# Quantised values read as 16-bit integers, and the passes of a quantised feed-forward shared out anew over three engines

**Profiler page.** One profiled execution on the slowest core, in us unless ns is written; L12 is line 12 of the kernel. 1 busy time (PEld: TensorE's weight loads), 2 busy tenths in 40 slices (PEclk: granted clock), 3 DMA queues, 4 the chain that ended last, 5 costly groups with the idle time before them and its releaser, 6 DMA issues.

```text
span 1538.9 us, 29380 instructions
## 1 busy us (share of the span) xinstructions
PE 1306.9 (85%) x12342; PEld 591.8 (38%) x12343; DVE 649.8 (42%) x929; ACT 1026.5 (67%) x1255; POOL 143.3 (9%) x129
## 2 busy tenths in 40 slices
PE   7759999999998799421966999999999554999996
PEld 4423333333332344311832333333333242666664
DVE  4454644444344444779363313323233475222221
ACT  4549999999997233775047999999999421222221
POOL 1130000000000000000022000000000001444442
PEclk9879999999999799655987999999999756999998
DMA  7673131131120000101224000010000290222222
GB/s 268 223 247 108 56 115 57 49 119 44 55 66 12 1 1 0 45 0 63 74 82 172 2 20 26 2 44 2 2 2 2 84 359 18 42 41 47 45 44 31
DMA packets 45668, 102.72 MB, mean 67 GB/s; under 512 B 3705, under 2 KB 27897, under 8 KB 44346
## 3 DMA queue, kind: packets, MB, share of 16 engines
q1 hardware_dynamic: 37608, 89.60, 16.7%
q0 software_dynamic: 7648, 10.55, 4.3%
q10 hardware_dynamic: 290, 0.79, 0.1%
HBM read 66.58 MB, written 34.66 MB: 66 GB/s over the span
## 4 chain that ended last, share of the span: by engine, by line
PE 81%; DVE 8%; ACT 6%; DMA 2%; issue 1%; POOL 1%; DVEq 0%; POOLq 0%; SPq 0%; ACTq 0%
PE ps L682 25%; PE ps L695 23%; PE ps L854 9%; PE ps L790 6%; PE ps L871 4%; PE ps L808 3%; PE ps L568 2%; PE ps L709 2%; PE ps L611 1%; DMA arena<-stack_q 1%; PE ps L863 1%; PE ps L637 1%; DVE amax L1494 1%; DVE arena L1493 1%; PE ps L816 1%
## 5 line engine op out<-in xcount | busy, mean ns | idle before, releaser
L1048 ACT ACTIVATE streams<-ps 128x1024 f32<-128x1024 f32 x832 | 765.6, 1263 | 8.7 <-PE ps L682 8.1
L682 PE MATMUL ps<-arena 99*32 99x512 bf16 x6656 | 465.4, 383 | 13.2 <-DMA arena<-stack_q 13.0
L695 PE MATMUL ps<-streams,arena 128*32 128x512 f32 x3328 | 431.1, 594 | 1.0 <-ACT streams L1048 1.0
L682 PEld LDWEIGHTS ps<-arena 99*32 99x32 bf16 x6656 | 152.9, 96 | 420.5 <-ACT streams L1048 219.5
L854 PE MATMUL ps<-arena,streams 128*128 x312 | 141.6, 597 | 1.7 <-ACT streams L1116 1.7
L1341 DVE COPY streams<-ps 128x512 f32<-128x512 f32 x32 | 22.1, 692 | 274.9 <-PE ps L695 274.9
L695 PEld LDWEIGHTS ps<-streams,arena 128*32 128x32 f32 x3328 | 100.8, 111 | 88.3 <-ACT streams L1048 2.8
L1344 DVE RECIPROCAL streams<-streams 128x512 f32<-128x512 f32 x32 | 107.3, 3353 | 1.1
L1632 DVE TENSOR_TENSOR streams<-ps,streams 128x512 f32<-128x512 f32 x39 | 27.0, 692 | 175.5 <-ACT streams L1132 99.8
L1132 ACT ACTIVATE streams<-ps 128x512 f32<-128x512 f32 x39 | 23.3, 597 | 115.1 <-PE ps L854 115.1
L790 PE MATMUL ps<-streams 128*128 128x512 f32 x192 | 85.8, 608 | 3.0 <-ACT streams L1067 3.0
(11 more groups left out here) (239 smaller groups left out, 1188.8 us busy)
## 6 DMA issues: line engine op xcount, KB each, us to landing
arena<-stack_q SPq DMA_DIRECT2D x8, 1584.0 KB
arena<-stack_k SPq DMA_DIRECT2D x8, 1287.0 KB
stage<-in_mask_Bx1xSxS_if SPq DMA_DIRECT2D x16, 400.5 KB, 3.2
stage<-in_mask_Bx1xSxS_if SPq DMA_DIRECT2D x16, 400.0 KB, 3.1
stack_q<-w_ffn SPq DMA_DIRECT2D x8, 768.0 KB, 4.2
stack_q<-w_ffn SPq DMA_DIRECT2D x8, 512.0 KB, 4.9
arena<-in_w_down SPq DMA_DIRECT2D x1, 4096.0 KB, 32.4
stack_k<-w_ffn SPq DMA_DIRECT2D x4, 624.0 KB, 3.2
```

Source lines behind the costliest of these rows:

```text
L682: last = mm(ps[32 * c:32 * c + 32, 2 * b + i, :], k_stack[0:STACK + NPART, blk, h, at:at + 32], q_ring[0:STACK + NPART, qb % 2, h, :], sta ...
L695: last = mm(ps[32 * i:32 * i + 32, 6 + g % 2, :], v_aug[:, k, g // 2 * 4 + i, g % 2 * DK:g % 2 * DK + 32], ring[:, (2 * t + i // 2) % RING ...
L1048: nc.scalar.activation(ring[:, n % RING, :], ps[:, 2 * (n % 3):2 * (n % 3) + 2, :].rearrange("p b n -> p (b n)"), ACT.Exp, scale=DK ** -0. ...
```

**Timings so far.**

| | before |
|---|---|
| median time of 3 runs (lowest to highest) | 1540.79 us (1540.34 to 1541.67) |
| profiled execution: own time | 1540.94 us |
| its span in the profile | 1538.9 us |
| TensorE matmul busy | 1306.9 us (85%) |
| VectorE busy | 649.8 us (42%) |
| ScalarE busy | 1026.5 us (67%) |
| POOL busy | 143.3 us (9%) |
| 617 to 685 us: TensorE, VectorE, ScalarE busy | 25.1, 51.8, 53.2 of 68 us |
| 685 to 722 us: the same | 1.9, 34.1, 25.4 of 37 us |
| 722 to 770 us: the same | 43.7, 20.8, 0.0 of 48 us |

**Reference program.**

```python
def act_qdq(x):
    qmax = 2.0 ** (ACT_BITS - 1) - 1.0            # 16 bits
    scale = jnp.maximum(jnp.max(jnp.abs(x)) / qmax, 1e-12)
    return jnp.clip(jnp.round(x / scale), -qmax - 1.0, qmax) * scale

def fixed_qdq_u16(x):
    scale = 1.0 / 65536.0
    return jnp.clip(jnp.round(x / scale), 0.0, 65535.0) * scale
...
x = act_qdq(x)
up = act_qdq(x @ lpbq_dequant(w_up).T)
gate = act_qdq(x @ lpbq_dequant(w_gate).T)
sig = fixed_qdq_u16(jax.nn.sigmoid(gate))
gate = act_qdq(gate * sig)
o = act_qdq(gate * up)
return o @ lpbq_dequant(w_down).T
```

**Change tried.** A rounded value is left as the sum with `MAGIC`, in float32. Its low 16 bits are then the rounded integer, and `codes` reads them as int16 (or uint16 for the sigmoid), with a step of two 16-bit elements. So the passes that subtract `MAGIC` and multiply with the scale are gone for `up`, `gate` and the gated product; the scale is put into the sigmoid's `scale` operand and into the next scale (`spread_product`). The clip of the rounded sigmoid is done by POOL. The odd rows of `gate` are quantised by ScalarE, the even ones by VectorE. `up` is quantised after the sigmoid loop, one row there and five in the next loop. The values are copied one row later. The last quantisation goes by tiles of 128 tokens in place of blocks of 512.

```diff
+        def codes(t, kind=I16):
+            return t.bitcast(kind).rearrange("p (n two) -> p n two", two=2)[:, :, 0]
...
 
             split_shift(0)
+            for r in range(RC):
+                pool.wait_ge(sem("sigmoid_rounded"), r + 1)
+                nc.gpsimd.tensor_scalar(sig[r % 2], sig[r % 2], MAGIC + U16 - 1, MAGIC, ALU.min, ALU.max).then_inc(sem("sigmoid_clipped"), 1)
...
 
                 for tb in range(QB):
-                    pe.wait_ge(sem("o_quantised"), tb + 1)
                     for k in range(TB):
+                        pe.wait_ge(sem("o_quantised"), tb * TB + k + 1)
...
 
-                def whole(t, q):
-                    step(nc.scalar.activation(t, t, ACT.Identity, scale=qscale[:, q, 1:2], bias=magic[:, 0:1]))
-                    step(nc.scalar.activation(t, t, ACT.Identity, bias=magic[:, 1:2]))
...
+                def whole(t, q):
+                    return nc.scalar.activation(t, t, ACT.Identity, scale=qscale[:, q, 1:2], bias=magic[:, 0:1])
                 for r in range(RC):
-                    act.wait_ge(sem("gate_quantised"), r + 1)
+                    if r % 2:
+                        step(whole(gate[:, r, :], 2))
+                    else:
+                        act.wait_ge(sem("gate_quantised"), r // 2 + 1)
                     if r >= 2:
                         act.wait_ge(sem("gated"), r - 1)
-                    nc.scalar.activation(sig[r % 2], gate[:, r, :], ACT.Sigmoid).then_inc(sem("sigmoid_done"), 1)
+                    nc.scalar.activation(sig[r % 2], codes(gate[:, r, :]), ACT.Sigmoid, scale=qscale[:, 2, 0:1]).then_inc(sem("sigmoid_done"), 1)
                     act.wait_ge(sem("sigmoid_done"), r + 1)
                     nc.scalar.activation(sig[r % 2], sig[r % 2], ACT.Identity, scale=U16, bias=magic[:, 0:1]).then_inc(sem("sigmoid_rounded"), 1)
-                    whole(up[:, r, :], 1)
-                    values1(3 * r, min(3 * r + 3, KT))
-                act.sem_inc(sem("up_quantised"), 1)
+                    if r:
+                        values1(3 * r - 3, min(3 * r, KT))
+                whole(up[:, 0, :], 1).then_inc(sem("up_quantised"), 1)
                 act.wait_ge(sem("gated_scaled"), 1)
-                for r in range(2, RC):
-                    whole(gate[:, r, :], 3)
-                    nc.scalar.activation(gate[:, r, :], gate[:, r, :], ACT.Copy, scale=qscale[:, 3, 0:1]).then_inc(sem("gated_quantised"), 1)
+                for r in range(1, RC):
+                    whole(gate[:, r, :], 3).then_inc(sem("gated_quantised"), 1)
+                    whole(up[:, r, :], 1).then_inc(sem("up_quantised"), 1)
...
 
+            def spread_product(tag, first, second, q):
+                step(v.tensor_reduce(amax1[:, 1:2], amax[:, 0, 0:RC], AX.X, ALU.max))
+                v.tensor_scalar(amax1[:, 0:1], amax1[:, 1:2], first, second, ALU.mult, ALU.mult).then_inc(sem("amax_made"), 1)
+                spread_max(tag, 1, q)
+                step(v.tensor_scalar(qscale[:, q, 1:2], qscale[:, q, 1:2], first, second, ALU.mult, ALU.mult))
...
-                quantise_gate(0)
+                whole(gate[:, 0, :], gate[:, 0, :], 2).then_inc(sem("gate_quantised"), 1)
                 for r in range(RC):
-                    if r + 1 < RC:
-                        quantise_gate(r + 1)
-                    dve.wait_ge(sem("sigmoid_rounded"), r + 1)
-                    step(v.tensor_scalar(sig[r % 2], sig[r % 2], MAGIC, U16 - 1, ALU.subtract, ALU.min))
-                    dve.wait_ge(sem("gate_quantised"), r + 1)
-                    v.scalar_tensor_tensor(gate[:, r, :], sig[r % 2], 1.0 / U16, gate[:, r, :], ALU.mult, ALU.mult).then_inc(sem("gated"), 1)
+                    if r % 2 and r + 1 < RC:
+                        whole(gate[:, r + 1, :], gate[:, r + 1, :], 2).then_inc(sem("gate_quantised"), 1)
+                    dve.wait_ge(sem("gate_quantised"), r // 2 + 1)
+                    dve.wait_ge(sem("sigmoid_clipped"), r + 1)
+                    v.tensor_tensor(gate[:, r, :], codes(gate[:, r, :]), codes(sig[r % 2], U16_INT), ALU.mult).then_inc(sem("gated"), 1)
                     dve.wait_ge(sem("gated"), r + 1)
...
+                spread_product("g", qscale[:, 2, 0:1], 1.0 / U16, 3)
                 dve.sem_inc(sem("gated_scaled"), 1)
-                for r in range(2):
-                    step(whole(gate[:, r, :], gate[:, r, :], 3))
-                    step(back(gate[:, r, :], gate[:, r, :], 3))
+                step(whole(gate[:, 0, :], gate[:, 0, :], 3))
                 for r in range(RC):
...
-                    step(v.scalar_tensor_tensor(gate[:, r, :], up[:, r, :], qscale[:, 1, 0:1], gate[:, r, :], ALU.mult, ALU.mult))
+                    step(v.tensor_tensor(gate[:, r, :], codes(gate[:, r, :]), codes(up[:, r, :]), ALU.mult))
...
-                def quantise_o(tb):
-                    o = gate[:, :, QW * tb:QW * tb + QW]
+                def quantise_o(t):
+                    o = gate[:, :, P * t:P * t + P]
                     step(whole(o, o, 4))
                     back(o, o, 4).then_inc(sem("o_quantised"), 1)
                 quantise_o(0)
...
+                quantise_o(1)
+                for t in range(T):
+                    if t + 2 < T:
+                        quantise_o(t + 2)
+                    dve.wait_ge(sem("ffn0_down"), t + 1)
+                    v.tensor_tensor(x_res[:, t, :], x_res[:, t, :], ps[:, t % 4, 0:D], ALU.add).then_inc(sem("ffn0_done"), 1)
```

More of the change, by code:

```diff
@@ L14 @@
 I32 = mybir.dt.int32
+I16 = mybir.dt.int16
+U16_INT = mybir.dt.uint16
 ALU = mybir.AluOpType
@@ L1423, in back @@
                 return v.tensor_scalar(dst, src, MAGIC, qscale[:, q, 0:1], ALU.subtract, ALU.mult)
-            def row(t, r):
-                return t[:, ds(r, 1), :].rearrange("p a n -> p (a n)")
+            def spread_product(tag, first, second, q):
[3 more added lines that the diff above has]
+                step(v.tensor_scalar(qscale[:, q, 1:2], qscale[:, q, 1:2], first, second, ALU.mult, ALU.mult))
             x_pair = region(ARENA - 2 * D, 2 * D).rearrange("p (k d) -> p k d", k=2)
@@ L1464, in ffn0 @@
                 spread_max("h", 2, 1)
-                def quantise_gate(r):
-                    step(whole(gate[:, r, :], gate[:, r, :], 2))
-                    back(gate[:, r, :], gate[:, r, :], 2).then_inc(sem("gate_quantised"), 1)
-                quantise_gate(0)
+                whole(gate[:, 0, :], gate[:, 0, :], 2).then_inc(sem("gate_quantised"), 1)
                 for r in range(RC):
-                    if r + 1 < RC:
-                        quantise_gate(r + 1)
-                    dve.wait_ge(sem("sigmoid_rounded"), r + 1)
-                    step(v.tensor_scalar(sig[r % 2], sig[r % 2], MAGIC, U16 - 1, ALU.subtract, ALU.min))
-                    dve.wait_ge(sem("gate_quantised"), r + 1)
-                    v.scalar_tensor_tensor(gate[:, r, :], sig[r % 2], 1.0 / U16, gate[:, r, :], ALU.mult, ALU.mult).then_inc(sem("gated"), 1)
+                    if r % 2 and r + 1 < RC:
[3 more added lines that the diff above has]
+                    v.tensor_tensor(gate[:, r, :], codes(gate[:, r, :]), codes(sig[r % 2], U16_INT), ALU.mult).then_inc(sem("gated"), 1)
@@ L1479, in ffn0 @@
                     dve.wait_ge(sem("gated"), r + 1)
[L1480 to L1483, removed]
+                    v.tensor_reduce(amax[:, 0, r:r + 1], gate[:, r, :], AX.X, ALU.max, apply_absolute_value=True).then_inc(sem("hidden_max"), 1)
@@ L1484, in ffn0 @@
+                dve.wait_ge(sem("hidden_max"), 2 * RC * QB + RC)
+                spread_product("g", qscale[:, 2, 0:1], 1.0 / U16, 3)
                 dve.sem_inc(sem("gated_scaled"), 1)
-                for r in range(2):
-                    step(whole(gate[:, r, :], gate[:, r, :], 3))
-                    step(back(gate[:, r, :], gate[:, r, :], 3))
+                step(whole(gate[:, 0, :], gate[:, 0, :], 3))
                 for r in range(RC):
[L1489 to L1492, removed]
-                    step(v.scalar_tensor_tensor(gate[:, r, :], up[:, r, :], qscale[:, 1, 0:1], gate[:, r, :], ALU.mult, ALU.mult))
+                    dve.wait_ge(sem("up_quantised"), r + 1)
+                    if r:
+                        dve.wait_ge(sem("gated_quantised"), r)
+                    step(v.tensor_tensor(gate[:, r, :], codes(gate[:, r, :]), codes(up[:, r, :]), ALU.mult))
@@ L1494, in ffn0 @@
                     v.tensor_reduce(amax[:, 0, r:r + 1], gate[:, r, :], AX.X, ALU.max, apply_absolute_value=True).then_inc(sem("o_max"), 1)
                 dve.wait_ge(sem("o_max"), RC)
-                v.tensor_reduce(amax1[:, 0:1], amax[:, 0, 0:RC], AX.X, ALU.max).then_inc(sem("amax_made"), 1)
-                spread_max("o", 1, 4)
-                def quantise_o(tb):
-                    o = gate[:, :, QW * tb:QW * tb + QW]
+                spread_product("o", qscale[:, 1, 0:1], qscale[:, 3, 0:1], 4)
```

**Estimate beforehand.** The prediction took VectorE and ScalarE to set the pace between two attention layers, TensorE mostly waiting. Savings of 12 + 3.1 + 2.5 = 17.6 us, all on the path, gave 1523 us, 8 in 10 between 1516 and 1531.

**Effect.** Change in run time: -1.5%.

The changed kernel takes 1518.15 us (median of 4 runs, 1516.88 to 1518.68) against 1541.23 us (4 runs, 1540.34 to 1541.95): 23.1 us less, ratio 0.985 with a 95% interval of 0.983 to 0.987. The forecast was 1523 us.

The account below looks back on a forecast made before the run.

Parts of the forecast that it names:

- forecast 12 us less: Sigmoid loop, ScalarE the slower engine: about 52 us in place of 64.0, 12 us less.
- forecast 20.4: Sigmoid loop: both ScalarE passes over up (2.08 and 2.00 us) leave five rows, 20.4 us less.
- forecast 6.3: Sigmoid loop: three added ScalarE quantising passes of gate, 6.3 us more.
- The first sigmoid started 1.3 us earlier: Start of the sigmoid loop: the first sigmoid starts one VectorE pass (1.29 us) earlier.
- The new waits: Sigmoid loop: clip exposed at the end, partly again when VectorE finishes row 0 before quantising row 2; 3 to 4 us.
- estimated at 2.4 to 6 us: POOL's clip of 2048 elements, estimated at 2.4 to 6 us; two-input operations on 512 elements took 1.46 us.
- VectorE's products stay at 2.3 us: Sigmoid loop: reading low halves of words costs VectorE the 2.3 us its two-input operations take now.
- forecast 3.9 less 0.8: Second loop, VectorE-limited: one of four passes left, 3.9 us less; longer scale computation gives back about 0.8.
- ScalarE's two passes per row: Second loop: ScalarE's two passes take 4.1 us per row, just under VectorE's 4.6.
- forecast 2.5 us less: Last quantisation: TensorE's wait for the first quantised block falls from 3.6 to about 1.1 us, 2.5 less; only the start saves.
- The way to the other side: Sigmoid loop: POOL clips of 12 us make it over 80 us, kernel near 1553 us; chance of slower 0.04.

**Why the prediction was right, and where its sizes were off.**

**The main cause.** The kernel became 23.1 us faster mainly because ScalarE has fewer passes in the sigmoid loop. In that loop (from VectorE's first quantising pass over `gate` to the last row's maximum) two ScalarE passes over `up` stood, in five rows of six, on the chain that ended last. One of them, the subtraction of the rounding constant, is not needed when the low half of the word is read as an integer. The other went behind the loop, for five rows into the next one, where VectorE is the slower engine and ScalarE had time. The loop fell from 64.0 to 48.1 us, 15.9 of the 23.1. With one pass put back it took 58.4 us and the kernel 1532.1 us. With two put back (the second a copy that only takes the time) it took 68.9 us and the kernel 1539.9 us, 0.9991 of the time before (0.9979 to 1.0003), with everything else of the change in place. So the two passes are worth 20.8 us; the change pays some of it back with three quantising passes over `gate` on ScalarE, and its other two stages give 3.2 and 1.9 us.

**The whole.** The forecast was 1523 us, between 1516 and 1531, and 17.6 us less than before. It was right in direction and range; the gain was 5.5 us larger, of which 4 us are the sigmoid loop and 1.7 us lie behind the stage, in work that no kernel here changes and that varies by 3.1 us between them.

**The sigmoid loop: forecast 12 us less, measured 15.9.** The forecast added up ScalarE's passes, as the engine that the loop waits for, and that account held. From the first sigmoid to the end of the last rounding ScalarE took 55.4 us before (623.56 to 679.00) and 40.1 us after (622.11 to 662.16). Five rows without the 4.15 us of the two up passes are 20.7 us less (forecast 20.4), and three gate passes with their hand-over, 2.13 us each, are 6.4 us more (forecast 6.3). The first sigmoid started 1.3 us earlier into the loop, as forecast. Two terms of the sum were off:

- The new waits were to cost 3 to 4 us and cost 1.2. The clip on POOL was estimated at 2.4 to 6 us from two-input operations of 512 elements; it takes 1.89 us. At the end of the loop that is 0.8 us more than before (6.72 us behind the last rounding, 5.94 before), and the third row waited 0.4 us for VectorE's quantising pass, 1.2 of whose 2.49 us are the hold-up beside a clip.
- ScalarE's copies of the attention values out of PSUM had no term. Between two rows they took 2.8 us each before, most of it a wait for TensorE's third product. After the change they took 2.8, 1.8, 2.8 and 2.1 us, about 1.9 us less in all. In the shortest the wait was 0.95 us in place of 1.89, and there TensorE's granted clock stood at 1.00 in place of 0.50 (2.4 against 1.2 GHz). Copying them a row later matters more than that: with the copies in their old place the loop was 4.1 us longer and the kernel took 1523.0 us. The forecast passed over this part of the change altogether; had the copies not been moved, the gain of the removed up passes would partly have become a wait for TensorE in the first row.

**The cost of reading 16-bit halves.** The forecast was that VectorE's products stay at 2.3 us. They took 2.29 us. ScalarE's sigmoid from int16 took 2.00 us against 1.91 from float32, 0.5 us over six rows, which the forecast left out. That isn't shown to be the price of the 16-bit read: this sigmoid now also takes its scale from `qscale`, and before the change ScalarE's pass with a scale from `qscale` took 2.08 us where the one without took 2.00.

**The second loop: forecast 3.9 less 0.8, measured 3.2 us less.** VectorE limits it as said. Three of the four quantising passes ahead of the products are gone, 4.0 us. The two scale computations, at the beginning and at the end, are longer by 0.5 and 0.6 us, a little more than the 0.8 forecast, and the six products are shorter by 0.06 us each (2.28 against 2.34), which the forecast didn't have. ScalarE's two passes per row hid: with one of them put back into the sigmoid loop this stage stayed at 34.3 us.

**The last stage: forecast 2.5 us less, measured 1.9.** The forecast took the saving from a shorter wait for the first quantised piece. Both passes over the first tile take 1.28 us, not 1.1, against 3.67 for a block: 2.4 us less. The tiles are 2.59 us apart in both, but the first result came 5.4 us after its quantised tile, and 4.9 us after its quantised block before; TensorE's granted clock was 0.50 (1.2 GHz) for most of that time in both. These 0.5 us can't be put down to the change: in five other kernels with the same tiles of 128 tokens the same distance was between 4.7 and 5.6 us, and with blocks of 512 tokens back it was 5.6. It was shortest in the kernel whose clock rose to 1.00 first, some 3.5 us after TensorE's first product there. With blocks of 512 tokens back the stage took 2.9 us more and the kernel 1522.4 us, and no gap opened between TensorE's tiles behind the second. So only the start was won.

**The way to the other side**, by which the kernel would have become slower, was a clip on POOL of 12 us each. It took 1.89 us. But POOL didn't help either: with the clip on VectorE the loop was 1.4 us shorter and the kernel as fast, 1518.1 us. Nor did it pay to have VectorE and ScalarE quantise the rows of `gate` by turns: with all of them quantised by VectorE the loop was 2.7 us shorter, the kernel 1518.3 us. These loops are shorter by 1.4 and 2.7 us, and the medians didn't fall. In the profiled executions the work ahead of the loop and behind the feed-forward took it back (0.3 and 1.4 us more in the first, 2.4 and 2.4 us more in the second); whether that holds for the other executions stays open.

**What to carry to other kernels.**

Find the engine that doesn't idle in the stage, and count its passes: there a pass costs its full time (here five passes of 2.08 us put back cost 10.3 us, and ten cost 20.8), and the idle time of the others says where a pass can go for nothing. A value rounded by a large constant needs no pass to take the constant off when the rounded value fits in 16 bits, its readers can read the low half with a stride, and the scale fits an operand they have or the next scale. When such a pass goes, look at what it had been hiding: here it had covered a wait for TensorE, and copies moved by one row kept 4.1 us.

**What the runs showed of the hardware.**

VectorE's scaling pass over 2048 float32 elements takes 1.28 us alone and 2.49 to 2.69 us when a clip on POOL of as many elements still runs as it starts; in each of these cases it ends 1.08 us after the clip does. VectorE's maximum over a row (2.29 us) isn't changed by a clip beside it. One clip that began 0.37 us ahead of the end of a VectorE product took 2.12 us in place of 1.89, in the kernel with all of `gate` quantised by VectorE. The Trainium skill, SBUF — State Buffer, section "Who interferes with whom", says that a VectorE instruction in a 2-port mode and a GpSimd instruction contend for one port pair, which the first to start holds for its whole length. The traces agree, if the scaling pass runs in such a mode, which they don't name: it ends when the clip is over and most of its own 1.28 us has passed. It matters when work goes to POOL in order to relieve VectorE. In the kernel with all of `gate` quantised by VectorE it added 1.4 us to VectorE's work in a row, which came to 7.13 us, and made VectorE the engine that never idles, where ScalarE's passes and copies take 6.84 us.

POOL's minimum and maximum over 2048 float32 elements in one instruction took 1.89 us, less than VectorE's float32 product of that size (2.29 us), and more than the same clip on VectorE (1.23 us).

Reading every second 16-bit half of a float32 row as int16 or uint16 cost VectorE's product nothing (2.29 us either way, though the float32 form also multiplied by a constant). ScalarE's sigmoid took 0.09 us more with it, 2.00 against 1.91 us, but it took its scale from `qscale` at the same time, and ScalarE's passes with a scale from there took 0.08 us more than those without before the change too (2.08 against 2.00 us). So no cost of the 16-bit read is shown.
